# Sort: the places' matmul reads its one-hots as they lie, and its result lies block by block in PSUM

## The chip, the cores and the metric

One core of a Trainium2 chip runs the whole kernel. The metric is the device time of one execution in microseconds (us); the time before is the median of three runs.

## What is computed

One graph-attention layer with a residual and a layer norm, over N = 12500 nodes of 128 features and E = 412500 edges (src, dst), the attention 64 wide:

```
q = (X @ Wq)[src];  k = (X @ Wk)[dst]
e = tanh(q + k);    scores = e @ Wphi;   exp_scores = exp(scores - max(scores))
alpha = exp_scores / (segment_sum(exp_scores, src)[src] + 1e-9)
out = segment_sum(alpha[:, None] * ((X @ Wy_w + Wy_b)[dst] + e @ We), src)
result = layernorm(X + out)
```

The edges come in the order of dst, and every sum runs over the edges of one src.

## The kernel before, in words

The kernel first brings the edges into the order of the 128-node block that their src lies in (NB = 98 blocks), and then works through them in tiles of 128 edges. It has five parts, divided by fences at which all engines wait for each other: an early part that counts the edges of each block in each of 3223 tiles, a plan, **the sort**, the building of lists, and the main loop with its end. The change lies in the sort alone.

The sort goes over 62 groups of 52 tiles (the last has 51). A group is cut into two chunks of 28 and 24 tiles, a chunk into batches of PB = 4 tiles. For every edge it finds its place within the group: the place where the run of its block starts for its tile (the base), plus the number of edges of that block in the partitions before it, plus FAR = 65536 as a mark. One batch goes like this:

- VectorE (line 762) makes `hot`, the one-hot of each edge's block, for a chunk. It lies as [batch of 4 tiles, block, tile in the batch]: neighbours are the 4 tiles of one block.
- TensorE (lines 821 and 822) makes the places in a PSUM bank of 4 x 98 = 392 columns. Line 821 starts the sum with the base: `ones` over two rows of `flat`, which a DMA of the SyncE queue (line 720) brought as [tile, block]. Line 822 adds `before_far` times the one-hots; it reads them turned round, as [tile, block], and its product counts the edges before and puts FAR at the edge's own block.
- The bank is read tile by tile. Of a group's 13 batches 11 are read by ScalarE, one instruction a tile (line 797): Relu of the 98 values less 65535, of which one is over 0, with the sum in `pos` (the profile shows a pair, the activation and the reading of its accumulator). Two (`BY_VECTOR`) are read by VectorE (line 755): the maximum over the 98 values of each tile, for four tiles at once.

Six PSUM banks (PL) take the batches in turn. TensorE waits for the reader of the batch six before ahead of line 821, and the readers wait for `placed`, which line 822 raises. When a group is read, VectorE splits the places into row and column (lines 772 to 780), makes one-hots of rows and columns and the records (lines 736, 740, 745), and TensorE adds them up, one matmul of 128 columns a tile (line 829). ScalarE and VectorE take the sum out (lines 804 and 767), and GpSimd writes the group into the sorted list with four indirect DMAs (line 839).

The order on every engine is written out by hand in `sort_steps`: for a group g and each of its chunks, the records of g - 1, the places of g, the one-hots of g + 1, and the adding of the chunk of records before. So TensorE runs the 14 matmuls of one chunk's places, then the 24 or 28 of line 829, then the 12 of the other chunk's places, and so on.

Of the kernel before, what the change touches and what calls it, by code (L numbers as in the profile page):

```python
# [32 lines left out]
def gnn_program(nc, x, src, dst, Wq, Wk, Wphi, Wy_w, Wy_b, We, out):  # L33
    f32, i32, u32 = mybir.dt.float32, mybir.dt.int32, mybir.dt.uint32
    bf16, f16 = mybir.dt.bfloat16, mybir.dt.float16
    ALU, ACT, AX = mybir.AluOpType, mybir.ActivationFunctionType, mybir.AxisListType
# [4 lines left out]
    NB = -(-N // PARTS)  # L41
# [8 lines left out]
    PB = 4  # L50
# [39 lines left out]
    with ctx:  # L90
# [7 lines left out]
        before_far = sb(ctx, "before_far", [PARTS, PARTS], bf16)  # L98
        ones = sb(ctx, "ones", [PARTS, PARTS], bf16)
# [6 lines left out]
        BOUND, NSHIFT, RMAX, GMAX, EPS9, TMP, NEAR = (stat[:, i:i + 1] for i in range(7))  # L106
# [521 lines left out]
        hot = sb(late, "block_onehots", [PARTS, 2, NHC, QUADS, NB, PB], bf16)  # L628
# [3 lines left out]
        FLATS = 2  # L632
# [91 lines left out]
        def vector_sort(e, line):  # L724
            for what, g, c in sort_steps():
                m = min(SORT_CHUNK, g_tiles[g] - c * SORT_CHUNK)
                a = g * TPG + c * SORT_CHUNK
                cols = slice(c * SORT_CHUNK, c * SORT_CHUNK + m)
                n = chunk_no(g, c)
                k = n % 2  # L730
                if what == "records":
                    if n >= 2:
                        e.wait_ge(records_added, n - 1)
                    e.wait_ge(places_split, g + 1)
                    for q, nq, w in pieces(m):
                        made = e.tensor_tensor(hotc[:, k, q:q + nq, :, 0:w], quads_of(pcol[:, g % 2, cols], q, nq, w, COLS),
                                               row1t[:, q:q + nq, :, 0:w], ALU.is_equal)
                    made.then_inc(cols_made, 1)
                    for q, nq, w in pieces(m):
                        e.tensor_tensor(hotr[:, k, q:q + nq, :, 0:w], quads_of(prow[:, g % 2, cols], q, nq, w, PARTS),  # L740
                                        row1s[:, q:q + nq, :, 0:w], ALU.is_equal)
                    e.wait_ge(cols_made, n + 1)
                    for part_, rec in enumerate((rec_hi, rec_lo)):
                        for q, nq, w in pieces(m):
                            made = e.tensor_tensor(recc[:, k, part_, q:q + nq, :, 0:w], hotc[:, k, q:q + nq, :, 0:w],  # L745
                                                   quads_of(rec[:, a:a + m], q, nq, w, COLS), ALU.mult)
                    made.then_inc(records_made, 1)
                elif what == "place":
                    if g >= 2:
                        e.wait_ge(places_split, g - 1)  # L750
                    for t0, mt in batches(g, c):
                        if t0 in BY_VECTOR:
                            b = batch_no[g, t0]
                            e.wait_ge(placed, b + 1)
                            e.tensor_reduce(pos[:, g % 2, t0:t0 + mt], PL[b % len(PL)][:, 0:mt * NB].rearrange("p (t b) -> p t b", b=NB),
                                            AX.X, ALU.max).then_inc(places_read_vector, 1)
                elif what == "hot":
                    if g >= 2:
                        t0, mt = batches(g - 2, c)[-1]
                        e.wait_ge(placed, batch_no[g - 2, t0] + 1)  # L760
                    for q, nq, w in pieces(m):
                        made = e.tensor_tensor(hot[:, g % 2, c, q:q + nq, :, 0:w], quads_of(blk[:, a:a + m], q, nq, w, NB),
                                               rowbc[:, q:q + nq, :, 0:w], ALU.is_equal)
                    made.then_inc(hots_ready, 1)
                elif what == "merge":
                    e.wait_ge(high_out, g + 1)
                    e.tensor_tensor(sortd[:, g, :], shi[:, :], OUTP[g % 2][:, COLS:2 * COLS], ALU.add).then_inc(group_merged, 1)  # L767
                elif what == "split":
                    T = g_tiles[g]
                    e.wait_ge(places_read_scalar, scalar_to[g])  # L770
                    e.wait_ge(places_read_vector, vector_to[g])
                    line.did(e.tensor_scalar(posi[:, 0:T], pos[:, g % 2, 0:T], -1.0, None, ALU.add))
                    line.after()
                    line.did(e.tensor_scalar(quads_by_vector(posi, g), quads_by_vector(pos[:, g % 2, :], g), -FAR, None, ALU.add))
                    line.after()
                    line.did(e.tensor_scalar(prc[:, 0, 0:T], posi[:, 0:T], COLS.bit_length() - 1, None, ALU.arith_shift_right))
                    line.did(e.tensor_scalar(prc[:, 1, 0:T], posi[:, 0:T], COLS - 1, None, ALU.bitwise_and))
                    line.after()
                    line.did(e.tensor_scalar(prow[:, g % 2, 0:T], prc[:, 0, 0:T], 1.0, None, ALU.add))
                    e.tensor_scalar(pcol[:, g % 2, 0:T], prc[:, 1, 0:T], 1.0, None, ALU.add).then_inc(places_split, 1)  # L780

        def scalar_sort(e):
            for what, g, c in sort_steps():
                n = chunk_no(g, c)
                if what == "place":
                    if g >= 2:
                        e.wait_ge(places_split, g - 1)
                    for t0, mt in batches(g, c):
                        if t0 in BY_VECTOR:
                            continue  # L790
                        b = batch_no[g, t0]
                        k = by_scalar[g, t0]
                        e.wait_ge(placed, b + 1)
                        if k >= 3:
                            e.wait_ge(places_read_scalar, k - 2)
                        for j in range(mt):
                            made = e.activation(past_far[:, k % 3, j, :], PL[b % len(PL)][:, j * NB:(j + 1) * NB], ACT.Relu, bias=NEAR,  # L797
                                                accum_out=pos[:, g % 2, t0 + j:t0 + j + 1])
                        made.then_inc(places_read_scalar, 1)
                elif what == "add" and c == chunks_in(g) - 1:  # L800
                    e.wait_ge(records_added, n + 1)
                    if g >= 1:
                        e.wait_ge(group_merged, g)
                    e.activation(shi[:, :], OUTP[g % 2][:, 0:COLS], ACT.Copy, scale=2048.0).then_inc(high_out, 1)

        def tensor_sort(e):
            for what, g, c in sort_steps():
                n = chunk_no(g, c)
                k = n % 2
                if what == "place":  # L810
                    if c == 0:
                        e.wait_ge(flat_loaded[g % FLATS], 32 * (g // FLATS + 1))
                    e.wait_ge(hots_ready, n + 1)
                    for t0, mt in batches(g, c):
                        b = batch_no[g, t0]
                        o = PL[b % len(PL)][:, 0:mt * NB]
                        if b >= len(PL):
                            was = reader_of[b - len(PL)]
                            e.wait_ge(places_read_vector if was in by_vector else places_read_scalar, by_vector[was] + 1 if was in by_vector else by_scalar[was] + 1)
                        h0 = t0 - c * SORT_CHUNK  # L820
                        e.matmul(o, ones[0:2, :], flat[:, g % FLATS, t0:t0 + mt, :], start=True, stop=False)  # L821
                        e.matmul(o, before_far[:, :], hot[:, g % 2, c, h0 // PB, :, 0:mt].rearrange("p b t -> p t b"), start=False, stop=True).then_inc(placed, 1)  # L822
                elif what == "add":
                    T, O = g_tiles[g], OUTP[g % 2]
                    e.wait_ge(records_made, n + 1)
                    if g >= 2:
                        e.wait_ge(group_merged, g - 1)
                    for t in range(min(SORT_CHUNK, T - c * SORT_CHUNK)):
                        made = e.matmul(O[:, 0:2 * COLS], hotr[:, k, t // PB, :, t % PB], recc[:, k, :, t // PB, :, t % PB], start=c + t == 0, stop=c * SORT_CHUNK + t == T - 1)  # L829
                    made.then_inc(records_added, 1)  # L830
# [654 lines left out]
```

## Time and profile before

| | us |
|---|---|
| median of 3 runs | 5587.25 (5586.05 to 5589.95) |
| the profiled execution | 5614.21 |
| its span, first to last instruction | 5612.4 |

The profile is of one execution. Times in its rows are us from the span's start, "mean ns" is that of one instruction. PE is TensorE's matmuls, PEld its weight loads, ACT ScalarE, DVE VectorE, POOL GpSimd; L821 is line 821. Matmuls are pipelined and their ends are modelled, so the time of one is better read from start to start. PEclk is the granted TensorE clock as a share of 2.4 GHz.

### The profile page before, as it was taken

To read this page: it belongs to the slowest core of one execution; us is meant where nothing else is said; L and a number is where in the kernel's file an instruction comes from. 1 tells how busy PE (TensorE), PEld (TensorE's weight loads), DVE (VectorE), ACT (ScalarE), POOL (GpSimd) and SP (SyncE) were. 2 spreads that over 40 slices of the span, in tenths; PEclk is the share of its full clock that TensorE was granted. 3 is DMA by queue.
4 is the path that set the end of the run, shared out by engine and by line. 5 is a ranking of instruction groups with operands and counts; after the bars stand their busy time and mean duration, and the time that the engine had idled before them with its cause. 6 is when DMAs were issued, how large, how long until landed. Compare 5 with 4: busy or idle time off the path is not lost. (4 is left out here: it accounts for less than half of the span.)

```text
span 5612.4 us, 116552 instructions
## 1 busy us (share of the span) xinstructions
PE 4169.8 (74%) x26293; PEld 3166.3 (56%) x26293; DVE 3632.7 (65%) x8200; ACT 2777.9 (49%) x10974; POOL 3457.3 (62%) x3516
## 2 busy tenths in 40 slices
PE   7989999996667666666766666676666766666777
PEld 6845555553555555555555555555555555555656
DVE  6478888886656656565565655656556656665566
ACT  3478888884434434444443444444344444443346
POOL 1013333323677777777777777777777777777771
PEclk9756666665777777777777777878778777777778
DMA  2200000001333333333333333333333333333334
GB/s 85 67 7 5 4 4 4 4 4 45 101 107 106 107 106 107 106 106 107 106 106 107 106 107 107 110 107 103 111 107 106 107 105 107 107 106 107 106 101 108
DMA packets 288910, 479.74 MB, mean 85 GB/s; under 512 B 96903, under 2 KB 208745, under 8 KB 287988
## 3 DMA queue, kind: packets, MB, share of 16 engines
q0 software_dynamic: 164032, 321.94, 20.6%
q1 hardware_dynamic: 106418, 145.33, 8.0%
q10 hardware_dynamic: 17794, 4.91, 0.4%
q8 instruction: 256, 4.19, 0.3%
q14 instruction: 410, 3.36, 0.2%
HBM read 456.45 MB, written 20.60 MB: 85 GB/s over the span
## 5 line engine op out<-in xcount | busy, mean ns | idle before, releaser
L1065 POOL DMA_INDIRECT gathered<-table,dst_rows x3252 | 3116.8, 958 | 1023.2 <-issue 953.3
L1100 PE MATMUL bank<-gathered,weighted_onehots 128*128 128x193 f32 x6592 | 1785.9, 431 | 352.8 <-DVE block_sums L1172 338.7
L1089 PE MATMUL bank<-q_parts,src_onehots_T 128*128 x9888 | 1118.8, 216 | 972.1 <-DVE src_onehots_T L1134 723.7
L1100 PEld LDWEIGHTS bank<-gathered,weighted_onehots 128*128 128x128 f32 x6592 | 1491.5, 254 | 409.0 <-ACT weighted_onehots L1120 340.5
L1089 PEld LDWEIGHTS bank<-q_parts,src_onehots_T 128*128 128x128 bf16 x9888 | 858.1, 106 | 1390.2 <-issue 1192.9
L1172 DVE TENSOR_TENSOR block_sums<-block_sums,bank 128x193 f32 x3296 | 1166.5, 354 | 530.9 <-issue 193.8
L1109 ACT ACTIVATE gathered<-gathered 128x256 f32<-128x256 f32 x824 | 346.1, 420 | 2140.5 <-DVE gathered L1148 2140.5
L1120 ACT ACTIVATE weighted_onehots<-src_onehots,edge_weight 128x128 f32<-128x128 bf16 x3296 | 1073.5, 396 | 26.8
L1148 DVE TENSOR_TENSOR gathered<-bank,gathered 128x256 f32<-128x256 f32 x824 | 349.2, 424 | 1077.7 <-DMA gathered<-table,dst_rows 1059.9
L797 ACT ACTIVATE places_past_far<-bank,stat 128x98 bf16<-128x98 f32 x2727 | 887.3, 401 | 129.4 <-DVE place_col L780 92.0
L839 POOL DMA_INDIRECT sorted_list<-sorted_groups,unit_destinations x248 | 319.5, 1288 | 830.3 <-DVE sorted_groups L767 766.4
L797 ACT ACTIVATION_READ_ACCUMULATOR places_past_far<-bank,stat 128x1 f32 x2727 | 707.1, 266 | 0.0
L822 PE MATMUL bank<-block_onehots,before_far 128*128 128x392 bf16 x806 | 408.7, 507 | 0.0
L829 PE MATMUL bank<-col_records,row_onehots 128*128 128x128 f16 x3223 | 403.0, 298 | 3.4 <-DVE col_records L745 3.4
L829 PEld LDWEIGHTS bank<-col_records,row_onehots 128*128 128x128 bf16 x3223 | 381.1, 125 | 29.2 <-issue 24.9
L1114 ACT ACTIVATE edge_weight<-scores,stat 128x4 f32<-128x4 f32 x824 | 244.9, 297 | 304.5 <-DVE scores L1158 296.1
L1158 DVE TENSOR_REDUCE scores<-e_times_phi 128x4 f32<-128x256 f32 x824 | 345.9, 420 | 28.0
L821 PE MATMUL bank<-base_parts_flat,ones 2*128 2x392 bf16 x806 | 349.7, 434 | 17.2 <-DMA base_parts_flat<-base_parts 14.5
L1156 DVE TENSOR_TENSOR e_times_phi<-gathered,phi 128x256 f32<-128x256 f32 x824 | 342.3, 415 | 0.4
L1137 DVE TENSOR_TENSOR src_onehots<-src_in_block,row_to_quad 128x2048 bf16<-128x2048 bf16 x206 | 249.0, 1209 | 0.0
L740 DVE TENSOR_TENSOR row_onehots<-place_row,row_to_sort_chunk 128x3584 bf16<-128x3584 bf16 (+1 forms) x125 | 233.8, 1871 | 0.0
L821 PEld LDWEIGHTS bank<-base_parts_flat,ones 2*128 2x128 bf16 x806 | 76.7, 95 | 276.2 <-issue 232.1
(181 smaller groups left out, 2293.1 us busy)
## 6 DMA issues: line engine op xcount, KB each, us to landing
src_in_block_rows<-src_in_block_list SPq DMA_DIRECT2D x206, 512.0 KB
gathered<-table SPq DMA_DIRECT2D x5632, 0.8 KB
gathered<-table,dst_rows POOLq DMA_INDIRECT x3252
table<-in_x SPq DMA_DIRECT2D x4, 1562.5 KB
x_in<-in_x SPq DMA_DIRECT2D x24, 256.0 KB, 2.8
x_again<-in_x SPq DMA_DIRECT2D x48, 128.0 KB, 2.2
out<-out_rows SPq DMA_DIRECT2D x48, 128.0 KB, 1.9
sorted_list<-sorted_groups,unit_destinations POOLq DMA_INDIRECT x248, 2.5
```

The costliest lines, as they stand in the source:

```text
L797: made = e.activation(past_far[:, k % 3, j, :], PL[b % len(PL)][:, j * NB:(j + 1) * NB], ACT.Relu, bias=NEAR, accum_out=pos[:, g % 2, t0 + ...
L821: e.matmul(o, ones[0:2, :], flat[:, g % FLATS, t0:t0 + mt, :], start=True, stop=False)
L822: e.matmul(o, before_far[:, :], hot[:, g % 2, c, h0 // PB, :, 0:mt].rearrange("p b t -> p t b"), start=False, stop=True).then_inc(placed, 1)
L829: made = e.matmul(O[:, 0:2 * COLS], hotr[:, k, t // PB, :, t % PB], recc[:, k, :, t // PB, :, t % PB], start=c + t == 0, stop=c * SORT_CHU ...
L1065: e.indirect_dma_start(slot[:, r, j, 0:ROW], None, table, bass.IndirectOffsetOnAxis(ap=gidx[:, t:t + 1].bitcast(u32), axis=0)).then_inc(ga ...
L1089: made = e.matmul(QK[q % 2][:, j * A:(j + 1) * A], ohT[:, c % 2, o:o + PARTS], q3[:, bass.ds(b + s_ * A, A)], start=s_ == 0, stop=s_ == 2)
L1100: made = e.matmul(SM[q % 2 * 2 + j // 2][:, o:o + SUMS], ohw[:, q % 3, j, :], slot[:, r, j, A:SLOT], start=True, stop=True)
L1109: e.activation(slot[:, r, :, ROW:ROW + A], slot[:, r, :, ROW:ROW + A], ACT.Tanh).then_inc(tanh_made, 1)
L1120: made = e.activation(ohw[:, q % 3, j, :], oh[:, c % 2, q % QUADS_PER_CHUNK, :, j], ACT.Copy, scale=wexp[:, q % 3, j:j + 1])
L1148: e.tensor_tensor(slot[:, r, :, ROW:ROW + A], QK[q % 2][:, 0:QUAD * A].rearrange("p (j f) -> p j f", f=A), slot[:, r, :, 0:A], ALU.add).th ...
L1158: e.tensor_reduce(score[:, q * QUAD:(q + 1) * QUAD], ephi[:, k], AX.X, ALU.add).then_inc(scored, 1)
L1172: e.tensor_tensor(sums[:, bass.ds(b, SUMS)], sums[:, bass.ds(b, SUMS)], SM[q % 2 * 2 + j // 2][:, o:o + SUMS], ALU.add).then_inc(accumulat ...
```

## The change

Four access patterns change; no instruction is added, left out or moved. Line 821 writes its 392 results in the order [block, tile] (it still reads `flat` as [tile, block], so each run of 98 neighbours goes out with a step of 4 words). Line 822 reads the one-hots in the order in which they lie, and writes in that order, without steps. Lines 797 and 755 read each tile's 98 places from PSUM with a step of 4 words instead of as neighbours.

```
# vector_sort, "place" (line 755)
-  e.tensor_reduce(pos[:, g % 2, t0:t0 + mt], PL[b % len(PL)][:, 0:mt * NB].rearrange("p (t b) -> p t b", b=NB),
+  e.tensor_reduce(pos[:, g % 2, t0:t0 + mt], PL[b % len(PL)][:, 0:mt * NB].rearrange("p (b t) -> p t b", t=mt),
                   AX.X, ALU.max).then_inc(places_read_vector, 1)
# scalar_sort, "place" (line 797)
   for j in range(mt):
-      made = e.activation(past_far[:, k % 3, j, :], PL[b % len(PL)][:, j * NB:(j + 1) * NB], ACT.Relu, bias=NEAR,
+      made = e.activation(past_far[:, k % 3, j, :], PL[b % len(PL)][:, 0:mt * NB].rearrange("p (b t) -> p t b", t=mt)[:, j, :], ACT.Relu, bias=NEAR,
                           accum_out=pos[:, g % 2, t0 + j:t0 + j + 1])
# tensor_sort, "place" (lines 821 and 822)
-  e.matmul(o, ones[0:2, :], flat[:, g % FLATS, t0:t0 + mt, :], start=True, stop=False)
-  e.matmul(o, before_far[:, :], hot[:, g % 2, c, h0 // PB, :, 0:mt].rearrange("p b t -> p t b"), start=False, stop=True).then_inc(placed, 1)
+  e.matmul(o.rearrange("p (b t) -> p t b", t=mt), ones[0:2, :], flat[:, g % FLATS, t0:t0 + mt, :], start=True, stop=False)
+  e.matmul(o.rearrange("p (b t) -> p t b", t=mt), before_far[:, :], hot[:, g % 2, c, h0 // PB, :, 0:mt], start=False, stop=True).then_inc(placed, 1)
```

## Rows read from the trace of the kernel before

**Rows 1.** The page's granted clock, the span in 40 slices, in tenths.
```profile
PEclk9756666665777777777777777878778777777778
```
**Rows 2.** Windows: length, busy us (instructions) of PE, PEld, DVE, ACT, POOL, then PEclk.
```profile
306.00:1328.00 1022.00, 1019.07 (x4736) 516.22 (x4737) 873.86 (x1161) 903.98 (x5503) 307.68 (x237) 0.62 0.02 4
...
801.00:802.00 1.00, 1.00 (x3) 0.20 (x3) 1.00 (x2) 1.00 (x7) 1.00 (x1) 1.00 0.00 0
...
811.00:812.00 1.00, 1.00 (x3) 0.20 (x2) 1.00 (x2) 1.00 (x8) 0.00 (x0) 0.50 0.00 0
```
**Rows 3.** The page's costliest groups: busy us, mean ns, idle before them.
```profile
L797 ACT ACTIVATE places_past_far<-bank,stat 128x98 bf16<-128x98 f32 x2727 | 887.3, 401 | 129.4 <-DVE place_col L780 92.0
...
L822 PE MATMUL bank<-block_onehots,before_far 128*128 128x392 bf16 x806 | 408.7, 507 | 0.0
...
L821 PE MATMUL bank<-base_parts_flat,ones 2*128 2x392 bf16 x806 | 349.7, 434 | 17.2 <-DMA base_parts_flat<-base_parts 14.5
```
**Rows 4.** Timeline of PE in the sort: start us, length us.
```profile
801.37 0.34 PE L821 MATMUL bank<-base_parts_flat,ones 2*128 2x392 bf16 x1
801.63 0.51 PE L822 MATMUL bank<-block_onehots,before_far 128*128 128x392 bf16 x1
802.07 0.34 PE L821 MATMUL bank<-base_parts_flat,ones 2*128 2x392 bf16 x1
...
808.66 0.51 PE L822 MATMUL bank<-block_onehots,before_far 128*128 128x392 bf16 x1
809.11 0.50 PE L821 MATMUL bank<-base_parts_flat,ones 2*128 2x392 bf16 x1
...
813.37 3.49 PE L829 MATMUL bank<-col_records,row_onehots 128*128 128x128 f16 x28
```
**Rows 5.** Timeline of PEld there, with the idle time before each.
```profile
801.63 0.10 PEld L822 LDWEIGHTS bank<-block_onehots,before_far 128*128 128x128 bf16 x1 [0.18 <-issue]
802.07 0.09 PEld L821 LDWEIGHTS bank<-base_parts_flat,ones 2*128 2x128 bf16 x1 [0.34 <-issue]
...
809.54 0.10 PEld L822 LDWEIGHTS bank<-block_onehots,before_far 128*128 128x128 bf16 x1 [0.34 <-issue]
```
**Rows 6.** Timeline of ACT there.
```profile
810.00 0.34 ACT L797 ACTIVATE places_past_far<-bank,stat 128x98 bf16<-128x98 f32 x1
...
810.32 0.34 ACT L797 ACTIVATE places_past_far<-bank,stat 128x98 bf16<-128x98 f32 x1
...
817.65 0.34 ACT L797 ACTIVATE places_past_far<-bank,stat 128x98 bf16<-128x98 f32 x1 [1.71 <-DVE place_col L780]
```
**Rows 7.** Timeline of DVE there.
```profile
805.32 0.56 DVE L755 TENSOR_REDUCE places<-bank 128x4 f32<-128x392 f32 x1
805.80 1.57 DVE L762 TENSOR_TENSOR block_onehots<-edge_block,row_to_nb_chunk 128x2744 bf16<-128x2744 bf16 x1
...
815.98 0.19 DVE L772 TENSOR_SCALAR places_int<-places 128x52 int32<-128x52 f32 x1 [1.39 <-ACT places_past_far L797]
```
**Rows 8.** Groups by shape ahead of the sort, ACT reading PSUM: busy us, mean ns.
```profile
L319 ACT ACTIVATE tile_block_counts<-bank 52x104 bf16<-52x104 f32 x61 | 15.0, 245 | 21.5 <-PE bank L366 21.5
L470 ACT ACTIVATE k_and_q<-bank 128x512 f32<-128x512 f32 x24 | 14.3, 598 | 22.4 <-PE bank L506 22.4
...
L470 ACT ACTIVATE k_and_q<-bank 128x256 f32<-128x256 f32 x1 | 0.4, 384 | 0.1
```
**Rows 9.** The same view, DVE reading PSUM.
```profile
L598 DVE SCALAR_TENSOR_TENSOR unit_destinations_f<-bank,unit_first_place 128x248 f32<-128x248 f32 x1 | 0.4, 407 | 0.0
```
**Rows 10.** Timeline of PE ahead of the sort, where the records' clock is 1.00.
```profile
104.38 0.50 PE L383 MATMUL bank<-tile_block_counts,ones 52*128 52x392 bf16 x1
104.81 0.52 PE L386 MATMUL bank<-tile_block_counts,before 52*52 52x392 bf16 x1
...
209.02 2.08 PE L506 MATMUL bank<-wk_wq,xT 128*128 128x128 f32 x8
...
212.01 1.10 PE L506 MATMUL bank<-wk_wq,xT 128*128 128x128 f32 x8
```

More of the change, by code:

```diff
@@ L820, in tensor_sort @@
                         h0 = t0 - c * SORT_CHUNK
-                        e.matmul(o, ones[0:2, :], flat[:, g % FLATS, t0:t0 + mt, :], start=True, stop=False)
-                        e.matmul(o, before_far[:, :], hot[:, g % 2, c, h0 // PB, :, 0:mt].rearrange("p b t -> p t b"), start=False, stop=True).then_inc(placed, 1)
+                        e.matmul(o.rearrange("p (b t) -> p t b", t=mt), ones[0:2, :], flat[:, g % FLATS, t0:t0 + mt, :], start=True, stop=False)
+                        e.matmul(o.rearrange("p (b t) -> p b t", t=mt), before_far[:, :], hot[:, g % 2, c, h0 // PB, :, 0:mt], start=False, stop=True).then_inc(placed, 1)
                 elif what == "add":
```

## The prediction

> **What bounds the kernel now.** I first looked at the span in slices [rows 1]: the granted TensorE clock is low, 0.5 to 0.8, from the third slice on. The change touches the sort alone, so I then read one window over it [rows 2]: from the first place matmul at 306 us to the last at 1328 us TensorE is busy for 1019 of 1022 us, while ScalarE has 904 and VectorE 874. The reader should see that TensorE has no idle time here, ScalarE 118 us and VectorE 148 us. Because a busy TensorE need not be TensorE at its rate, I went to the order of its instructions and took durations from start to start, since matmul ends are modelled. Fences close the sort off, so what it gains or loses goes one to one into the total.
>
> Each batch of four tiles is two matmuls of 392 columns, L821 (base) and L822 (one-hots), 806 of each [rows 3]. The clock has two levels here [rows 2]: 1.00 (2.4 GHz) in 801 to 802 us, 0.50 (1.2 GHz) in 811 to 812 us. The rows of the batches [rows 4] show what each level does:
> - At 2.4 GHz L821 takes 0.26 to 0.27 us (801.37 to 801.63) and L822 0.44 us (801.63 to 802.07): 0.70 us a batch.
> - At 1.2 GHz both take 0.44 us (808.66 to 809.11 for L822, then 809.11 to the weight load at 809.54 for L821 [rows 5]): 0.87 us a batch.
>
> The weight loads say the same without modelled ends [rows 5]: each load lasts 0.09 to 0.10 us, and the gap ahead of the next, in which the columns stream, is 0.18 us after the fast L821, but 0.34 us after the fast L822 and after the slow L821. So L822 streams its 392 columns in 0.34 us at both levels and gains nothing from the clock. Its moving operand is the one of the two that is read with a step (four bf16, 8 bytes).
>
> How many batches run fast? The modelled lengths of L821 are about 0.34 us fast and 0.50 us slow [rows 4]; their mean is 0.434 [rows 3], so about 0.41 of 806, or 332 batches, are fast and 474 slow. At 0.70 us that is 234 us, and a mean clock of 0.62 over 1022 us [rows 2] makes 245 us at the high level: the two agree. The fast stretches follow the runs of L829 (28 in 3.49 us [rows 4]); in the places the clock falls again.
>
> **The change, part by part.** No instruction, wait, transfer or semaphore is added, dropped or moved; the DMA queues of SyncE and GpSimd get the same work. Four access patterns change.
>
> 1. L822 reads its one-hots contiguously and writes contiguously. At the slow clock it already takes what the contiguous L821 takes, so there it gains 0. At the fast clock it should come down to L821's 0.27 us: 332 x 0.17 = 56 us off TensorE, which has no idle time to swallow it.
>
> 2. L821 now writes its 392 results with a step of 16 bytes between neighbours. No TensorE write with a step is in the trace, so I bound it. Below: 0, as the engine that writes could be as free as ScalarE is in reading (part 3). Above, by the nearest row for a stepped TensorE stream of the same 392 columns: L822 itself, 0.34 instead of 0.18 us of streaming at the fast clock and nothing more at the slow one; that is 332 x 0.17 = 56 us. One level further up, if a step halves the stream at either clock, each slow L821 costs another 0.34 us (474 x 0.34 = 161 us). I take the middle value, that of L822's row: same engine, same shape, a step in the innermost dimension. What speaks for it besides is that ScalarE's reads show PSUM serving about one stepped word in 0.84 ns [rows 8], 392 of which are 0.33 us, and no row shows it doing better.
>
> The Trainium skill says on PSUM (PSUM — Partial Sum Buffer, Specifications) that its lines are 8 bytes and that a non-contiguous pattern slows matmuls significantly. No run here shows it yet; by that rule the 56 us of part 1 are paid back at least, and the sum is zero or a loss.
>
> 3. ScalarE (L797) reads each tile's 98 places with a step of 16 bytes. A stepped PSUM read of ScalarE is in the trace: L319, whose innermost step is 13 words. It takes 0.245 us for 104 elements, where contiguous L470 takes 0.598 for 512 and 0.384 for 256 [rows 8], so 0.84 ns an element and 0.257 for 104. The step costs nothing. I enter 0. Cover if I am wrong: the pair of L797 instructions has a pitch of 0.32 us [rows 6], and 118 us of idle over 2727 tiles allow 43 ns more each; its wait of 1.71 us ahead of a group's first tile [rows 6] would shrink first.
>
> 4. VectorE's reduction (L755), two a group, has a pitch of 0.48 us (805.32 to 805.80 [rows 7]) for 392 elements. With a step of 8 bytes in PSUM, L598 takes 0.407 us for 248 [rows 9], which is 1.04 ns an element and a fixed part: no cost there. I enter 0. If 16 bytes doubled its stream, 124 x 0.41 = 51 us would be hidden in VectorE's 148 us of idle, of which the wait for ScalarE (1.39 us [rows 7]) is the larger part of each group.
>
> The sum: -56 + 56 + 0 + 0 = 0. Against the profiled execution, 5614 us with a span of 5612.4, that leaves 5614; this execution is 27 us (0.5%) longer than the median of the runs, 5587.25, so the forecast for a median is 5587 us. The two costs keep their place within a batch: L821 0.44, L822 0.27, 0.70 together, and the next batch starts when it did.
>
> **The rivals.** *The stepped write is free.* For it: no row shows such a price, and ScalarE's stepped reads have none. Against it: the word rate above. Then a fast batch takes 0.53 us. With the same 332 fast batches the gain is 56 us; if the fast stretches keep their 234 us, 438 batches fit, and the further 106 save 0.34 us each: 92 us. ScalarE's 118 us of idle leave room for either. I take 65 us, since part of a fast stretch then falls on L829, which is no faster in it: 5522 us.
>
> *The stepped write halves at the slow clock too* (the other side). Place: L821 in the 474 slow batches, 0.44 us going to 0.78. Price 161 us: 5748 us. It decides early: 23 ns more on each slow L821 are 11 us. For it: nothing in the trace bounds a stepped write. Against it: the stepped read of L822 costs nothing at the slow clock [rows 4, 5].
>
> *L822's 0.17 us is not its step's*, but comes with 128 rows or with adding to what lies in PSUM, while L821 pays for its step. Then only the 56 us of part 2 are left: 5643 us. For it: L383 to L386 takes 0.43 us with 52 rows and contiguous runs of 98 columns where the records show a clock of 1.00 [rows 10]. Against it: those records read 1.00 for both speeds of one line, eight of L506 in 2.08 us at 209 us and in 1.10 us at 212 us [rows 10], so L383 may well have run at the lower level, and then proves nothing.
> The Trainium skill (SBUF — State Buffer, Specifications) says that two or more hits in each 16-byte line keep full bandwidth, and a step of 8 bytes has two; by that rule L822's step is free, its change of order gains nothing, and this rival's result follows. The trace, 0.44 against 0.27 us, disagrees as far as it goes.
>
> **How the numbers follow.** Even exchange 0.47; free write 0.33; halved at both clocks 0.12; not the step 0.06; anything else 0.02. The likeliest gives 5587 us. The range takes in the even exchange and the free write with its bounds (5495 to 5531), cut a little at the thin end: 5500 to 5600, leaving out 0.20. A measurement of this kernel can tell about 0.2%, 11 us, from no change. The exchange need not be quite even (33 ns on each fast L821 are 11 us): of its 0.47 I give 0.05 to either side. Faster 0.33 + 0.05 = 0.38; same 0.37, and 0.01 of the rest, 0.38; slower 0.12 + 0.06 + 0.05 + 0.01 = 0.24.
>
> **What would show it.** Right: at clock 1.00, L821 to L822 0.44 us and L822 to the next L821 0.27 us, sum 0.70; at 0.50, both still 0.44; the last place matmul near 1328 us; L797's pitch 0.32, L755's 0.48. The forecast is wrong if a fast batch takes 0.53 us and the sort ends 56 us or more earlier, or if slow L821 exceeds 0.46 us. L822 still at 0.44 us at the high clock would mean that the step was never its limit, and a L797 pitch above 0.36 us that ScalarE has become the bound.

## The result and the profile after

The change makes the kernel slower: 5822.84 us, median of 8 runs, against 5588.71 us, a ratio of 1.042 (95% interval 1.0405 to 1.0441). The profiled execution took 5843.84 us with a span of 5842.0. Of the thirteen traces here (one of each kernel) three have their first place matmul at 306 us and ten at 284 to 291 us, where the plan ahead of it was granted a higher clock (0.87 to 0.91 from 220 to 284 us, against 0.50 in the three); so I compare the length of the sort and not its end.

The page of the kernel after, its granted clock in 40 slices and the two place matmuls among the costliest groups (busy us, mean ns, idle before):

```profile
PEclk9755555555567877778777877777777777777778
...
L821 PE MATMUL bank<-base_parts_flat,ones 2*128 2x392 bf16 x806 | 619.7, 769 | 14.5 <-DMA base_parts_flat<-base_parts 14.5
...
L822 PE MATMUL bank<-block_onehots,before_far 128*128 128x392 bf16 x806 | 382.8, 475 | 0.0
```

Against [rows 3] L821 has grown from 434 to 769 ns and L822 has shrunk from 507 to 475; against [rows 1] the clock stands at 0.5 through nearly all of the sort. The windows over the sort and at two places in it (PE, PEld, DVE, ACT, POOL busy, then the granted clock):

```profile
306.00:1566.00 1260.00, 1259.62 (x4733) 519.34 (x4734) 871.97 (x1162) 917.60 (x5505) 263.30 (x238) 0.54 0.02 3
...
804.00:805.00 1.00, 1.00 (x4) 0.28 (x3) 1.00 (x1) 1.00 (x8) 0.00 (x0) 1.00 0.00 0
814.00:815.00 1.00, 1.00 (x3) 0.14 (x2) 1.00 (x2) 1.00 (x8) 1.00 (x1) 0.50 0.00 0
```

Beside [rows 2]: the places now take 1260 us instead of 1022. That 238 us is the loss; the two profiled executions differ by 229.6 us, as the rest of the kernel took 9 us less, and the medians by 234. TensorE still has no idle time, VectorE's work is what it was (872 against 874), ScalarE's nearly (918 against 904). The timeline of PE at the two places:

```profile
804.01 0.50 PE L821 MATMUL bank<-base_parts_flat,ones 2*128 2x392 bf16 x1
804.45 0.34 PE L822 MATMUL bank<-block_onehots,before_far 128*128 128x392 bf16 x1
804.72 0.50 PE L821 MATMUL bank<-base_parts_flat,ones 2*128 2x392 bf16 x1
...
813.00 0.83 PE L821 MATMUL bank<-base_parts_flat,ones 2*128 2x392 bf16 x1
813.77 0.51 PE L822 MATMUL bank<-block_onehots,before_far 128*128 128x392 bf16 x1
814.21 0.83 PE L821 MATMUL bank<-base_parts_flat,ones 2*128 2x392 bf16 x1
```

and of its weight loads at the slow place, with the gap in which the columns stream:

```profile
813.76 0.10 PEld L822 LDWEIGHTS bank<-block_onehots,before_far 128*128 128x128 bf16 x1 [0.66 <-issue]
814.20 0.10 PEld L821 LDWEIGHTS bank<-base_parts_flat,ones 2*128 2x128 bf16 x1 [0.34 <-issue]
```

At 2.4 GHz the two costs change places, as forecast: L821 0.44 us, L822 0.27, 0.71 a batch. At 1.2 GHz L822 is what it was, 0.44, but L821 takes 0.77 instead of 0.44 [rows 4, 5]: its 392 columns stream in 0.66 us instead of 0.34. A slow batch costs 1.20 us instead of 0.87.

ScalarE and VectorE, which now read with a step, show no cost. A pair of L797 has a pitch of 0.32 us as in [rows 6], L755 one of 0.47 (806.94 to 807.41) as in [rows 7]:

```profile
812.61 0.34 ACT L797 ACTIVATE places_past_far<-bank,stat 128x98 bf16<-128x98 f32 x1
...
812.93 0.35 ACT L797 ACTIVATE places_past_far<-bank,stat 128x98 bf16<-128x98 f32 x1
```
```profile
806.94 0.56 DVE L755 TENSOR_REDUCE places<-bank 128x4 f32<-128x392 f32 x1
807.41 1.37 DVE L762 TENSOR_TENSOR block_onehots<-edge_block,row_to_nb_chunk 128x2352 bf16<-128x2352 bf16 x1
```

**The sum by batches.** L821's modelled length is 0.497 us fast and 0.829 slow, its mean 0.769, so about 0.18 of the batches ran fast, 146 instead of 332. Before: 332 x 0.70 + 474 x 0.87 = 645 us. After: 146 x 0.71 + 660 x 1.20 = 896 us. The sum gives +251 us, the trace +238; it is good to about 15 us. Two terms make it: the slow L821, 474 x 0.33 = 156 us at the old share of fast batches, and 186 batches that fell to the slow level, 186 x (1.20 - 0.70) = 93 us.

### The profile page after: what moved, and what is told of

It reads as the page before. It is cut to its first block and busy times, and to the rows that moved or that the text cites. A ratio compares the mean times of both kernels' runs of the same rounds, so it can differ in the third digit from the quotient of the medians.

```text
span 5842.0 us, 116552 instructions
## 1 busy us (share of the span) xinstructions
PE 4408.8 (75%) x26293; PEld 3171.7 (54%) x26293; DVE 3630.0 (62%) x8200; ACT 2791.2 (48%) x10974; POOL 3404.2 (58%) x3516
## 5 line engine op out<-in xcount | busy, mean ns | idle before, releaser
L797 ACT ACTIVATE places_past_far<-bank,stat 128x98 bf16<-128x98 f32 x2727 | 886.3, 369 | 281.8 <-PE bank L822 136.2
L839 POOL DMA_INDIRECT sorted_list<-sorted_groups,unit_destinations x248 | 273.5, 1103 | 1114.3 <-DVE sorted_groups L767 1050.4
L797 ACT ACTIVATION_READ_ACCUMULATOR places_past_far<-bank,stat 128x1 f32 x2727 | 638.3, 234 | 0.0
L821 PE MATMUL bank<-base_parts_flat,ones 2*128 2x392 bf16 x806 | 619.7, 769 | 14.5 <-DMA base_parts_flat<-base_parts 14.5
L829 PE MATMUL bank<-col_records,row_onehots 128*128 128x128 f16 x3223 | 403.5, 298 | 3.4 <-DVE col_records L745 3.4
L829 PEld LDWEIGHTS bank<-col_records,row_onehots 128*128 128x128 bf16 x3223 | 382.0, 126 | 25.2 <-issue 21.1
L822 PE MATMUL bank<-block_onehots,before_far 128*128 128x392 bf16 x806 | 382.8, 475 | 0.0
L822 PEld LDWEIGHTS bank<-block_onehots,before_far 128*128 128x128 bf16 x806 | 81.4, 101 | 487.2 <-issue 487.2
L736 DVE TENSOR_TENSOR col_onehots<-place_col,row_to_cols_sort_chunk 128x1792 bf16<-128x1792 bf16 (+1 forms) x125 | 127.2, 1018 | 256.5 <-PE bank L829 253.4
```

The lines of the kernel that those rows point to most:

```text
L821: e.matmul(o.rearrange("p (b t) -> p t b", t=mt), ones[0:2, :], flat[:, g % FLATS, t0:t0 + mt, :], start=True, stop=False)
L822: e.matmul(o.rearrange("p (b t) -> p b t", t=mt), before_far[:, :], hot[:, g % 2, c, h0 // PB, :, 0:mt], start=False, stop=True).then_inc( ...
```

## The experiments

My theory after the result: the stepped TensorE write is the whole loss, at the slow clock above all. Rivals: the stepped reads of ScalarE and VectorE, or the block order as such; a price of L821's alone (two rows, first write of a sum); and for the second term, that stepped work itself holds the clock down. All ratios are to the kernel before, on the same chip.

**The step on the reading side instead.**

```
-  e.matmul(o.rearrange("p (b t) -> p t b", t=mt), ones[0:2, :], flat[:, g % FLATS, t0:t0 + mt, :], ...)
+  e.matmul(o.rearrange("p (b t) -> p b t", t=mt), ones[0:2, :], flat[:, g % FLATS, t0:t0 + mt, :].rearrange("p t b -> p b t"), ...)
```

> L821 keeps the changed kernel's order in PSUM but takes its step on the reading side (SBUF, 196 bytes) instead of the writing side; ScalarE and VectorE still read PSUM with a step. Theory (the stepped TensorE write is the whole loss): a slow L821 goes from 0.77 us back to about 0.44, a fast batch stays at 0.70, and the kernel comes back to the time before, 5589 us (5570 to 5610). Rival A (the readers' steps or the order cost the time): it stays near 5823. Rival B (a wide read step costs what the write step did): L821 0.77 at the slow clock, 5823 as well, but then with L797's pitch unchanged at 0.32.

Measured: 5846.34 us, ratio 1.0451 (1.0429 to 1.0473). The timeline of PE, first two at clock 1.00, then at 0.50:

```profile
804.59 0.82 PE L821 MATMUL bank<-base_parts_flat,ones 2*128 2x392 bf16 x1
805.34 0.34 PE L822 MATMUL bank<-block_onehots,before_far 128*128 128x392 bf16 x1
...
809.17 0.82 PE L821 MATMUL bank<-base_parts_flat,ones 2*128 2x392 bf16 x1
809.92 0.51 PE L822 MATMUL bank<-block_onehots,before_far 128*128 128x392 bf16 x1
```

My number missed, and rival B is what happened: L821 takes 0.75 us, about what the stepped write took, but at both levels of the clock. A read step of 196 bytes is therefore dearer than L822's old one of 8 bytes (0.34 us of streaming; here 0.75 us less the weight load's 0.10, 0.65). So the run gave L821 a new price, and its time cannot tell whether the stepped write was the whole loss; the next two had to.

**Pairs.** L821 writes two neighbouring words at a time, and reads two tiles' rows in turn (the one batch of three tiles, at the very end, keeps the form of the run before).

```
+  e.matmul(o.rearrange("p (b q t) -> p q b t", q=mt // 2, t=2), ones[0:2, :],
+           flat[:, g % FLATS, t0:t0 + mt, :].rearrange("p (q t) b -> p q b t", t=2), start=True, stop=False)
```

> L821 writes pairs of neighbouring words (8 bytes) with a step between the pairs, and reads with a step as in the run with the turned read. If pairs are enough for a full write: the same as that run, slow L821 0.44 us, about 5589 us. If the write wants longer runs: slow L821 between 0.44 and 0.77 us, each 0.01 us of it 5 to 7 us of the total. If the place of the step does not matter: 0.77, near 5823 us.

Measured: 5594.27 us, ratio 1.0008 (0.9995 to 1.0021): the time before, with ScalarE and VectorE still reading with their steps. The timeline of PE at clock 0.50 and at 1.00 (L822 is now the base, L825 the one-hots):

```profile
802.80 0.51 PE L822 MATMUL bank<-base_parts_flat,ones 2*128 2x392 bf16 x1
803.24 0.51 PE L825 MATMUL bank<-block_onehots,before_far 128*128 128x392 bf16 x1
...
812.32 0.50 PE L822 MATMUL bank<-base_parts_flat,ones 2*128 2x392 bf16 x1
812.76 0.34 PE L825 MATMUL bank<-block_onehots,before_far 128*128 128x392 bf16 x1
813.03 0.50 PE L822 MATMUL bank<-base_parts_flat,ones 2*128 2x392 bf16 x1
```

The base's matmul is back at 0.44 us at the slow clock: runs of two words are enough for a full write there. At the fast clock it takes 0.44 us too, as with single words; whether its write or its read, which now changes rows at each element, holds it there, this run does not tell. That clears the order and both readers, and leaves the single-word write as what cost 0.33 us in every slow batch. It is also the even exchange that I had forecast, in a kernel that has it: 0.44 and 0.27 at the fast clock, and no gain.
The Trainium skill (Advanced Engine Details and Errata, PSUM Cachelines) asks that every two consecutive elements be contiguous; at 1.2 GHz this run agrees, 0.44 us with pairs against 0.77 without.

**Both matmuls write with the step.**

```
-  e.matmul(o.rearrange("p (b t) -> p b t", t=mt), before_far[:, :], hot[:, g % 2, c, h0 // PB, :, 0:mt], ...)
+  e.matmul(o.rearrange("p (b t) -> p t b", t=mt), before_far[:, :], hot[:, g % 2, c, h0 // PB, :, 0:mt].rearrange("p b t -> p t b"), ...)
```

> Doubles the suspected cost: L822 too reads its one-hots turned and writes with the step of 4 words. Theory: at the slow clock L822 goes from 0.44 to 0.77 us, at the fast one from 0.27 to 0.44; with 660 slow and 146 fast batches as in the changed kernel that is 660 x 0.33 + 146 x 0.17 = 243 us more, 6066 us (6040 to 6250, the upper end if no batch stays fast). Rival (the price belongs to the first write of a sum, or to the matmul of two rows): L822 0.44 at both levels as before the change, 5823 to 5850 us.

Measured: 5906.32 us, ratio 1.0577 (1.0547 to 1.0606). The timeline of PE at clock 0.50 and at 1.00, and L821 among the groups:

```profile
802.23 0.83 PE L821 MATMUL bank<-base_parts_flat,ones 2*128 2x392 bf16 x1
802.99 0.83 PE L822 MATMUL bank<-block_onehots,before_far 128*128 128x392 bf16 x1
803.75 0.83 PE L821 MATMUL bank<-base_parts_flat,ones 2*128 2x392 bf16 x1
...
810.97 0.50 PE L821 MATMUL bank<-base_parts_flat,ones 2*128 2x392 bf16 x1
811.39 0.51 PE L822 MATMUL bank<-block_onehots,before_far 128*128 128x392 bf16 x1
811.84 0.50 PE L821 MATMUL bank<-base_parts_flat,ones 2*128 2x392 bf16 x1
```
```profile
L821 PE MATMUL bank<-base_parts_flat,ones 2*128 2x392 bf16 x798 | 525.7, 659 | 0.0
```

The price is the write's, whichever matmul makes it: L822, with 128 rows and adding to what is there, pays the same 0.76 us slow and 0.44 fast. It also had a stepped read, which adds nothing: 0.34 us of read and 0.34 us of write stream at the fast clock make a matmul of 0.44 us, as either did alone. The total was 160 us under my figure, since the share of fast batches is 0.52 here ((0.83 - 0.659) / 0.33) where I had put 0.18. The kernel with the most stepped work has more fast batches than the kernel before (0.41) and the changed one (0.18); so stepped work does not hold the clock down by its amount.

**No step on either side.** 124 small matmuls by the identity turn the base, now [block, tile], at the end of the plan; their result goes through ScalarE into the part of `sortd` that the group itself fills later, and the DMA brings runs of 52 tiles.

```
+  made = e.matmul(bank[i % 4][0:NB, j * TPG:(j + 1) * TPG], base[0:TPG, part_, g0 + j, :], identb[0:TPG, 0:TPG], start=True, stop=True)
...
-  e.matmul(o.rearrange("p (b t) -> p t b", t=mt), ones[0:2, :], flat[:, g % FLATS, t0:t0 + mt, :], ...)
+  e.matmul(o.rearrange("p (b t) -> p b t", t=mt), ones[0:2, :], flat[:, g % FLATS, :, t0:t0 + mt], ...)
```

> The base is turned to block order once, by 124 small matmuls at the end of the plan, so that neither L821 nor L822 has a stepped write, and L821 reads runs of four neighbours (8 bytes). Theory: slow batch 0.87, fast batch 0.53 us; with at least the 332 fast batches of before the sort is 56 to 92 us shorter than before, less 0 to 10 us for the turning: 5497 to 5543 us. Rival A (runs of 8 bytes are read as slowly as single steps): fast batch 0.70, 5589 to 5600 us. Rival B (the readers' steps cost the time): near 5823 us.

Measured: 5477.59 us, ratio 0.9801 (0.9782 to 0.9821), faster than both kernels. The window over its places, its timeline of PE at clock 1.00 (L840 is the base, L841 the one-hots), and the turning's group:

```profile
290.00:1201.00 911.00, 899.15 (x4759) 516.02 (x4760) 866.35 (x1161) 892.69 (x5510) 333.63 (x237) 0.69 0.03 5
```
```profile
805.43 0.35 PE L840 MATMUL bank<-base_parts_flat,ones 2*128 2x392 bf16 x1
805.71 0.34 PE L841 MATMUL bank<-block_onehots,before_far 128*128 128x392 bf16 x1
805.98 0.35 PE L840 MATMUL bank<-base_parts_flat,ones 2*128 2x392 bf16 x1
```
```profile
L540 PE MATMUL bank<-identity_bf,base_parts 52*98 52x52 bf16 x124 | 10.5, 258 | 0.0
```

A fast batch takes 0.55 us: L822's read step was worth 0.17 us, as part 1 of the prediction had it, and runs of 8 bytes are read at nearly full rate (0.28 us against 0.27). The sort's places take 908 us (the last one ends at 1198; the window runs a little past it), 113 less than before; by the sum, with about 0.69 of the batches fast, 559 x 0.55 + 247 x 0.87 = 522 us against 645. My range ended 20 us too high because its far bound, 92 us, counted on 438 fast batches and 559 came. The turning's 10.5 us lie beside VectorE's end of the plan, and the first place matmul is at 290 us here as in the run with pairs. Now TensorE (899 of 911 us), ScalarE (893) and VectorE (866) are all busy for nearly the whole window.

**The contiguous read alone,** by one-hots made as [tile, block], in before's order.

```
-  made = e.tensor_tensor(hot[:, g % 2, c, q:q + nq, :, 0:w], quads_of(blk[:, a:a + m], q, nq, w, NB), rowbc[:, q:q + nq, :, 0:w], ALU.is_equal)
+  e.tensor_tensor(hot[:, g % 2, c, 0:m, :], blk[:, a:a + m].rearrange("p (t b) -> p t b", b=1).to_broadcast([PARTS, m, NB]), rowbc[:, 0:m, :], ALU.is_equal)
```

> The order of before throughout (tile by tile in PSUM, no stepped PSUM access), with the one-hots made as [tile, block], so that L822 reads contiguously: the one gain that the change was after, alone. Theory: L822 0.27 us at the fast clock, a fast batch 0.53 us as in the run with the turned base. VectorE's one-hots (L762, 5096 elements a group at 0.57 ns) compare with a broadcast along the innermost dimension instead of a middle one: if their pace holds, 5480 to 5535 us; if it falls to 1.04 ns an element, 62 x 2.4 = 149 us more of VectorE, which had 148 us idle: VectorE is then the bound and the kernel takes 5589 to 5640 us. Rival (L822's extra time was never its read step): fast batch 0.70 us, 5589 or more.

Measured: 5605.11 us, ratio 1.0016 (1.0005 to 1.0026). The groups of L761 (the one-hots), a window over the places (they run from 284 to 1322 us), and PE at clock 1.00:

```profile
L761 DVE TENSOR_TENSOR block_onehots<-edge_block,row_to_nb_chunk 128x2744 bf16<-128x2744 bf16 x62 | 186.3, 3004 | 0.3 <-issue 0.3
```
```profile
289.00:1326.00 1037.00, 954.14 (x4759) 518.63 (x4759) 1018.13 (x1166) 904.79 (x5490) 343.77 (x239) 0.64 0.02 4
```
```profile
802.63 0.34 PE L819 MATMUL bank<-base_parts_flat,ones 2*128 2x392 bf16 x1
802.90 0.34 PE L820 MATMUL bank<-block_onehots,before_far 128*128 128x392 bf16 x1
803.17 0.34 PE L819 MATMUL bank<-base_parts_flat,ones 2*128 2x392 bf16 x1
```

The gain is there (0.54 us a fast batch), and VectorE has become the bound: its compare of 2744 elements takes 3.00 us where L762 took 1.57 [rows 7], and it is busy for 1018 of 1037 us. Both halves of the expectation hold, with the second deciding the time. Here L822 writes as it did before and reads without a step, so its 0.17 us were the read step's.

**What moves the share of fast batches.** Six runs ahead of which I held that it is how the runs of L829 fall in time. Each puts further L821 matmuls, of 98 columns or whole, whose results the next one overwrites, ahead of each chunk's first batch (in one run ahead of a group's first alone); the code below is that of two whole ones.

```
+  if t0 == c * SORT_CHUNK:
+      e.matmul(o.rearrange("p (b t) -> p t b", t=mt), ones[0:2, :], flat[:, g % FLATS, t0:t0 + mt, :], start=True, stop=True)
+      e.matmul(o.rearrange("p (b t) -> p t b", t=mt), ones[0:2, :], flat[:, g % FLATS, t0:t0 + mt, :], start=True, stop=True)
```

> The changed kernel with one more matmul ahead of each chunk's places (98 columns of the base with the step of 4 words, overwritten by the batch that follows): more work, about 0.26 us a slow chunk, 124 x 0.26 = 32 us. Theory on the clock (the share of fast batches, 0.18 in the changed kernel against 0.41 before, hangs on how the runs of L829 fall in time and not on the amount of stepped work, since the run with two stepped writes has 0.51): the share moves, and where it comes back to 0.4 the kernel takes 806 x 0.22 x 0.50 = 89 us less, net 5766 us (5740 to 5800). Rival (slow streams alone hold the clock down): share 0.18, 5855 us.

> The same more matmul, but ahead of the first chunk of a group alone: 62 x 0.26 = 16 us of work. Theory on the clock: the share of fast batches moves away from 0.18, by another amount than with one a chunk; 5750 to 5839 us. Rival: share 0.18, 5839 us.

> The changed kernel with a whole L821 more ahead of each chunk's places (392 columns with the step, overwritten by the next): 0.77 us a slow chunk, 0.44 a fast one. It brings the time from one run of L829 to the next to about that of the run with two stepped writes, where 0.51 of the batches were fast. Theory on the clock (how the runs of L829 fall in time decides): share near 0.5, so 257 more batches at 0.70 instead of 1.20 us, -129 us, against +75 us of work: 5770 us (5740 to 5800). Rival (more stepped work, or the kind of matmul, holds the clock down): share 0.18 or less, 5823 + 95 = 5918 us.

> The same with two more L821 ahead of each chunk. Theory on the clock: the share moves again, to no value that I can name; the time is 5823 plus about 124 x 2 x 0.7 = 174 us of work, less 403 us for each 1.0 that the share lies over 0.18. Rival: share 0.18 or less, 6000 us.

> The kernel before with such a matmul ahead of each chunk's places (98 columns, no steps): 124 x 0.18 = 22 us of work on an engine without idle time. If the share of fast batches stays at 0.41: 5611 us. Theory on the clock: the share may move either way, each 0.1 of it is 806 x 0.1 x 0.17 = 14 us; 5590 to 5640 us, and the sum of batches by their level accounts for the difference.

> The kernel before with a whole L821 more ahead of each chunk (392 columns, no step: 0.44 us slow, 0.27 fast). There is no stepped write in it. Theory on the clock: the share of fast batches moves away from 0.41 as it did to 0.24 with the 98-column matmul; the time is 5589 + about 50 us of work, and 14 us more for each 0.1 that the share falls: 5620 to 5670 us. Rival (only stepped work moves the share): share 0.41, 5635 us.

Measured, with the share from the mean length of the base's matmul as above (the runs come from three chips; the kernel before took 5588.71 us in the first line's comparison, 5594.94 in that of the 98-column runs and 5591.17 in that of the whole ones):

| | us | share of fast batches |
|---|---|---|
| changed kernel | 5822.84 | 0.18 |
| + 98 columns a chunk | 5832.54 | 0.16 |
| + 98 columns a group | 5827.59 (5794.77 to 5836.5) | 0.25 |
| + one whole L821 a chunk | 5828.23 | 0.34 |
| + two | 5978.82 | 0.13 |
| before | 5588.71 | 0.41 |
| + 98 columns a chunk | 5622.2 | 0.24 |
| + one whole L821 a chunk | 5632.41 | 0.31 |

Each share is that of one execution, and good to about 0.05: the base's matmul behind an added one has another modelled length, as the timeline below shows. L822's mean lengths, which have no such neighbour, give 0.19, 0.20, 0.25, 0.31 and 0.16 for the five lines of the changed kernel. The base's matmul among the groups of the kernels with one and with two whole L821 more:

```profile
L823 PE MATMUL bank<-base_parts_flat,ones 2*128 2x392 bf16 x805 | 575.5, 715 | 0.0
```
```profile
L824 PE MATMUL bank<-base_parts_flat,ones 2*128 2x392 bf16 x805 | 633.3, 787 | 0.0
```

and the timeline of PE with one (L822 is the added matmul, L823 the base; at the fast clock, then at the slow one):

```profile
806.68 0.60 PE L822 MATMUL bank<-base_parts_flat,ones 2*128 2x392 bf16 x1
807.08 0.53 PE L823 MATMUL bank<-base_parts_flat,ones 2*128 2x392 bf16 x1
...
815.26 0.83 PE L822 MATMUL bank<-base_parts_flat,ones 2*128 2x392 bf16 x1
815.81 0.94 PE L823 MATMUL bank<-base_parts_flat,ones 2*128 2x392 bf16 x1
```

In the order of the stepped work added to the changed kernel (none, 98 columns a group, 98 a chunk, one whole, two) the share goes 0.18, 0.25, 0.16, 0.34, 0.13. With one whole L821 more a chunk the ratio to the kernel before stays at 1.042: the added ones cost 0.40 us fast and 0.55 slow from start to start, 59 us in all, and 0.16 x 806 = 129 batches came back from 1.20 to 0.71 us (63 us). In the kernel before, without any stepped write, a matmul of 98 columns takes the share from 0.41 to 0.24. The added ones cost 0.06 us each there, 8 us in all, and the lost fast batches 0.17 x 806 x 0.17 = 23 us; the kernel took 27 us more. So the rival is out: the share is not set by the amount of stepped writing. That timing sets it fits all eight lines, but a theory that allows any share is hardly tested by that, and my figures for it failed twice (0.4 expected and 0.16 found, 0.5 expected and 0.34 found). What sets the share stays open. That the change's 186 lost fast batches came from the longer slow L821 moving the runs of L829 is argued and not shown.

## Why the prediction was wrong, step by step

- **What bounds the sort:** held. TensorE has no idle time in either kernel, and the sort's 238 us reach the total but for 9 us that the rest of the kernel took less.
- **Part 1, L822's read:** held at both levels, 0.27 us fast and 0.44 slow, and again in the four kernels without a single-word write.
- **Part 2, L821's write:** this is the step that failed. I took "L822 itself, 0.34 instead of 0.18 us of streaming at the fast clock and nothing more at the slow one". The first half is right to 0.01 us; at the slow clock the stream takes 0.66 us. The reason I gave, ScalarE's word in 0.84 ns, was a rate of ScalarE's reading, and said nothing about TensorE's writing. A stepped read costs the same at both levels (0.34 and 0.34 at 8 bytes, 0.65 and 0.65 at 196), a stepped write twice as much at the lower one (0.34 and 0.66). From the stepped read's row I carried over a property that the write does not have.
- **The forecast and the rivals:** what came is the rival "The stepped write halves at the slow clock too", which I gave 0.12. Its mechanism and its place are right. Its price, 161 us, is right for its own term (156) and leaves out the other, 93 us, because I kept the 332 fast batches of before in it; nothing in the prediction said why the share should stay. I had no row for a stepped write, and the range left out the one bound of my own at which the price is not small.
The Trainium skill's sentence (PSUM — Partial Sum Buffer, Specifications), a significant slowing by a non-contiguous pattern, agrees with the trace, 0.66 us against 0.34; I had read it as the even exchange or worse, and weighed the second reading too low.
- **Parts 3 and 4, the stepped reads of ScalarE and VectorE:** held, pitches 0.32 and 0.47 us; the runs with pairs and with the turned base keep these reads at no cost.
- **The rival "not its step's":** out. Without the step L822 takes 0.27 us in all five kernels that read so, one of them with L821 and both writes as before.
The Trainium skill's rule (SBUF — State Buffer, Specifications) that two hits in each 16-byte line keep full bandwidth does not hold for this read: 0.34 us of streaming with the step, 0.18 without, at 2.4 GHz.
- **The free write:** out, though a larger gain, 111 us, was to be had by another way, with no single-element step left on either side.

## What to carry to other kernels

Where a transposed order has to be paid somewhere, let the engine pay that does not care: here ScalarE and VectorE read PSUM with a step for nothing, while TensorE paid for a step in what it reads or writes. Keep TensorE's PSUM writes in runs of at least two words, which at 1.2 GHz was enough here. When an unknown price is bounded by another operation's row, ask at which clock that row was taken, and keep the far bound in the range unless a row of the same kind of access excludes it.

## What the runs showed of the hardware that I had not expected

- A TensorE write of single words with a step takes 1.68 ns a column at 1.2 GHz and 0.87 ns at 2.4 GHz (0.66 and 0.34 us for 392), about two periods of the granted clock each; in pairs the 392 take 0.34 us at 1.2 GHz, as without a step, and 0.34 us at 2.4 GHz too, with a read that changes rows at each element.
- A TensorE read of bf16 with a step takes the same time at either level: 0.34 us for 392 columns with 8 bytes and 128 rows, 0.65 us with 196 bytes and two rows.
- With TensorE never idle in the sort, one or two added matmuls a chunk moved the share of batches at 2.4 GHz between 0.13 and 0.34 in the changed kernel, which there is worth 0.21 x 806 x 0.49 = 83 us.
